# Layer 0: two more stage slots, the first four heads stacked apart, fetches behind the loop; layer 3: filler products and another order in the last batch

## The diff under test

- Position tiles have six stage slots: four where they were, and two in `sg`. The tiles made ahead of the loop stay the same (`EARLY` is the old `STAGE`).
- The stacks of batch 0 are loaded in two parts, heads 0 to 3 and heads 4 to 15, with a semaphore for each; the second part of the keys is issued behind the fourth store instead of the second.
- The fetches of `maskf`, `wg`, `wu` and `wd` move from the loop to behind it; `b1` and `bv1` move from step 23 to step 17.
- 16 instead of 8 constant products (`keep_busy`: ones times ones into a scores bank) stand ahead of the first position tile.
- In layer 3's last batch, constant products stand ahead of five waits of TensorE (3, 7, 2, 11 and 3 of them). The router's exponential goes ahead of both tanh on ScalarE in every batch: one round earlier in the last, at the head of its round in the others. In the last batch the coefficients go ahead of the gate on VectorE.

```diff
@@ -67,7 +67,7 @@
 LEFT_AT = {7: ("k0", 1, 0), 11: ("k0", 1, 1), 16: ("k2", 2, 0), 20: ("k2", 2, 1), 22: ("k2", 3, 0), 26: ("k2", 3, 1)}
-STAGE, SKEW = 4, 8
+STAGE, SKEW, SLOTS, EARLY = 6, 8, 4, 4
 SLICE8 = float(DH) ** -0.5
@@ -105,7 +105,7 @@
     first(0); m.append(("k0.0", "A")); first(1)
-    add("qer", STAGE + 1, "A")
+    add("qer", EARLY + 1, "A")
     m.extend((("v0.0", "V"), ("qer.5", "A"), ("qer.6", "A")))
@@ -166,8 +166,8 @@
         arenaB = sb("arenaB", [P, NB8])
-        stage = arenaB[:, 0:STAGE * 512].rearrange("p (n w) -> p n w", n=STAGE)
-        skewed = arenaB[:, STAGE * 512:(STAGE + SKEW) * 512].rearrange("p (n w) -> p n w", n=SKEW)
+        stage = arenaB[:, 0:SLOTS * 512].rearrange("p (n w) -> p n w", n=SLOTS)
+        skewed = arenaB[:, SLOTS * 512:(SLOTS + SKEW) * 512].rearrange("p (n w) -> p n w", n=SKEW)
         cwB = arenaA[:, 0:8192].rearrange("p (e t) -> p e t", e=E)
@@ -332,6 +332,7 @@
                                                       ("kp_stored", "qp_stored", "ks_loaded", "qs_loaded"))
+        qs_first, ks_first = sem("qs_first"), sem("ks_first")
         rel_stored = [sem(f"rel_stored{i}") for i in range(STAGE)]
@@ -372,6 +373,11 @@
+        def stage_slot(r):
+
+            i = r % STAGE
+            return stage[:, i, :] if i < SLOTS else sg[:, i - SLOTS, :]
+
         def rows_of(b):
@@ -441,19 +447,26 @@
+            def head_parts(b, first, rest):
+
+                return [(0, 4, first), (4, NH - 4, rest[b])] if b == 0 else [(0, NH, rest[b])]
+
             def stack_queries(n, b):
                 sp.wait_ge(qp_stored[b], 16 * (n + 1))
-                src = bass.AP(qpd.tensor, qpd[n, b].offset, [[NH * S, NPART * DH], [0, NPART], [1, NH * S]])
-                sp.dma_start(QS[:, b].rearrange("p h t -> p (h t)"), src).then_inc(qs_loaded[b], 16)
-
-            def stack_keys(n, b):
+                for h, heads, signal in head_parts(b, qs_first, qs_loaded):
+                    src = bass.AP(qpd.tensor, qpd[n, b].offset + h * S,
+                                  [[NH * S, NPART * DH], [0, NPART], [1, heads * S]])
+                    sp.dma_start(QS[:, b, h:h + heads].rearrange("p h t -> p (h t)"), src).then_inc(signal, 16)
+
+            def stack_keys(n, b, part=slice(None)):
                 sp.wait_ge(kp_stored[b], 16 * NPART * (n + 1))
-                for a in range(NPART):
-                    src = bass.AP(kpd.tensor, kpd[n, b].offset, [[NH * S, NPART * DH], [1, NH * S]])
-                    sp.dma_start(KS[NPART * DH * a:NPART * DH * (a + 1), b].rearrange("p h t -> p (h t)"), src) \
-                        .then_inc(ks_loaded[b], 16)
+                for h, heads, signal in head_parts(b, ks_first, ks_loaded)[part]:
+                    for a in range(NPART):
+                        src = bass.AP(kpd.tensor, kpd[n, b].offset + h * S, [[NH * S, NPART * DH], [1, heads * S]])
+                        sp.dma_start(KS[NPART * DH * a:NPART * DH * (a + 1), b, h:h + heads]
+                                     .rearrange("p h t -> p (h t)"), src).then_inc(signal, 16)
@@ -487,7 +500,7 @@
                 emptied(sp, f"qer.{r}")
-                sp.dma_start(relpos[r], stage[:, r % STAGE, :]).then_inc(rel_stored[r % STAGE], 16)
+                sp.dma_start(relpos[r], stage_slot(r)).then_inc(rel_stored[r % STAGE], 16)
@@ -501,11 +514,11 @@
                     store_rel(r)
-                if r == 1:
-                    stack_keys(0, 0)
-                if 1 <= r <= STAGE:
+                if r in (1, 3):
+                    stack_keys(0, 0, slice(0, 1) if r == 1 else slice(1, 2))
+                if 1 <= r <= EARLY:
                     load_rel(r - 1)
-                elif r >= STAGE + LAG:
+                elif r >= EARLY + LAG:
                     load_rel(r - LAG)
@@ -518,13 +531,9 @@
                         fetch(n, I[n])
-                if r == 23:
-                    for n in ("b1", "maskf"):
-                        fetch(n, I[n])
+                if r == 17:
+                    fetch("b1", I["b1"])
                     fetch("bv1", I["bv1"].partition_broadcast(P))
-                if r in (29, 30, 31):
-                    for n in (("wg",), ("wu",), ("wd",))[r - 29]:
-                        fetch(n, I[n])
             experts(0, 0)
@@ -533,7 +542,7 @@
                 store_keys(1, b)
-            for n in ("wq1", "wq2", "wv2", "wo2", "maski", "wr2", "gb1", "gb2"):
+            for n in ("wg", "wu", "wd", "wq1", "wq2", "wv2", "wo2", "maski", "wr2", "gb1", "gb2", "maskf"):
                 fetch(n, I[n])
@@ -747,7 +756,7 @@
                     act.wait_ge(rel_stored[r % STAGE], 16 * (r // STAGE))
-                take(f"qer.{r}", stage[:, r % STAGE, :])
+                take(f"qer.{r}", stage_slot(r))
@@ -809,6 +818,12 @@
                     nc.scalar.activation(xnT[:, rows_of(b)], bank[:, 0:S], ACT.Copy).then_inc(misc_emptied_a, 1)
+                for behind in (5, 6):
+                    b = _batch3(r, behind)
+                    if b is not None and (b == NB - 1) == (behind == 5):
+                        act.wait_ge(router_in, 2 + b + 1)
+                        c = slice(2 * b, 2 * b + 2)
+                        nc.scalar.activation(rw[:, 1, c], rw[:, 0, c], ACT.Exp).then_inc(router_exp, 1)
                 for k in range(2):
@@ -816,12 +831,6 @@
                             .then_inc(silu3, 1)
-                b = _batch3(r, 6)
-                if b is not None:
-                    act.wait_ge(router_in, 2 + b + 1)
-                    c = slice(2 * b, 2 * b + 2)
-                    nc.scalar.activation(rw[:, 1, c], rw[:, 0, c], ACT.Exp).then_inc(router_exp, 1)
-
             def latent_attention():
@@ -971,7 +980,7 @@
             keys_part1(kf, kparts, 0)
-            for r in range(STAGE + 1):
+            for r in range(EARLY + 1):
                 rel(r)
@@ -1307,8 +1316,11 @@
                 if b is not None:
+                    if b == NB - 1:
+                        latent_coefficients(b)
                     latent_gate(2 * b)
-                    latent_coefficients(b)
+                    if b < NB - 1:
+                        latent_coefficients(b)
                 b = _batch3(r, 7)
@@ -1746,7 +1758,9 @@
                 if h == 0 and t % 2 == 0:
-                    pe.wait_ge(qs_loaded[t // 2], 16)
+                    pe.wait_ge(qs_loaded[t // 2] if t else qs_first, 16)
+                if t == 0 and h == 4:
+                    pe.wait_ge(qs_loaded[0], 16)
                 bank = room(f"qer.{r}")
@@ -1758,8 +1772,11 @@
                 if layer in (0, 2) and h == 0 and t % 2 == 0:
-                    pe.wait_ge(ks_loaded[b], 16 * NPART * (1 + layer // 2))
-                    pe.wait_ge(qs_loaded[b], 16 * (1 + layer // 2))
+                    pe.wait_ge(ks_loaded[b] if t else ks_first, 16 * NPART * (1 + layer // 2))
+                    pe.wait_ge(qs_loaded[b] if t else qs_first, 16 * (1 + layer // 2))
+                if layer in (0, 2) and t == 0 and h == 4:
+                    pe.wait_ge(ks_loaded[0], 16 * NPART * (1 + layer // 2))
+                    pe.wait_ge(qs_loaded[0], 16 * (1 + layer // 2))
                 if u >= 2:
@@ -1870,6 +1887,7 @@
                 if b is not None:
+                    keep_busy(3 if b == NB - 1 else 0, SC[0])
                     bank = room(f"wo3.{b}")
@@ -1879,6 +1897,7 @@
                 if b is not None:
+                    keep_busy(7 if b == NB - 1 else 0, SC[0])
                     bank = room(f"ln9.{b}")
@@ -1886,6 +1905,7 @@
                 if b is not None:
+                    keep_busy(2 if b == NB - 1 else 0, SC[0])
                     bank = room(f"router3.{b}")
@@ -1902,6 +1922,7 @@
                 if b is not None:
+                    keep_busy(11 if b == NB - 1 else 0, SC[0])
                     bank = room(f"sT.{b}")
@@ -2058,9 +2080,9 @@
             first_queries(1)
-            keep_busy(8, SC[0])
+            keep_busy(16, SC[0])
             pe.wait_ge(es_ready, 1)
-            for r in range(STAGE + 1):
+            for r in range(EARLY + 1):
                 rel(r)
```

## What the kernel has to compute

```python
# layer 0, attention: 16 heads of 8; Er is a 256 x 8 table of relative positions
QEr  = einsum('bhsd,ld->bhsl', q, Er)
Srel = skew(QEr)            # pad one column on the left, reshape, drop the first row
QK   = einsum('bhsd,bhtd->bhst', q, k)
attn = softmax(where(causal, (QK + Srel) / sqrt(8), -inf))
out  = einsum('bhst,bhtd->bhsd', attn, v)
...
# layer 3, feed-forward behind the latent attention: 8 experts of rank 32, the best 2 per row
xn = layer_norm(x); logits = xn @ gate_w; coefficients = softmax(top 2 of logits)
h  = silu(xn @ Wu[e]) * (xn @ Wv[e]) * coefficient[e]
x  = x + tanh(gate) * sum over e of (h @ Wo[e])
```

## The kernel as it stood

| | before |
|---|---|
| median of 3 runs | 751.77 us (749.34 to 755.55) |
| profiled execution, its own time | 746.35 us |
| its span | 744.2 us |
| mean granted TensorE clock | 0.952 |
| TensorE busy | 674.9 us (91%) |
| VectorE, ScalarE busy | 529.5 us (71%), 417.1 us (56%) |
| moved by DMA | 63.59 MB |

### Its profile

How to read it: one execution, slowest core, us unless ns; L and a number is a source line. 1 busy time by engine, 2 the same in 40 slices (tenths; PEclk the granted TensorE clock), 3 DMA queues, 4 the chain that set the end, 5 groups by cost and what they waited for, 6 DMA issues and landing times.

```text
span 744.2 us, 13656 instructions
## 1 busy us (share of the span) xinstructions
PE 674.9 (91%) x4542; PEld 536.7 (72%) x4542; DVE 529.5 (71%) x1563; ACT 417.1 (56%) x907; POOL 198.0 (27%) x227
## 2 busy tenths in 40 slices
PE   6599899999999999987979999899999899999984
PEld 4398799877777887676968998766743477576762
DVE  6277689777899986498759997648758466656553
ACT  2576777376666763343146664478435576666640
POOL 3132232332444541110100000228624332233201
PEclk9588999989999999999979999899999999999997
DMA  4899998575322000000160002025031000000000
GB/s 131 244 311 284 282 336 284 147 167 164 137 71 71 2 0 29 0 2 0 27 173 2 1 1 79 15 82 202 17 89 25 1 2 2 1 9 2 8 2 15
DMA packets 45216, 63.59 MB, mean 85 GB/s; under 512 B 5955, under 2 KB 26523, under 8 KB 43995
## 3 DMA queue, kind: packets, MB, share of 16 engines
q1 hardware_dynamic: 45146, 62.72, 28.1%
HBM read 44.28 MB, written 16.32 MB: 81 GB/s over the span
## 4 chain that ended last, share of the span: by engine, by line
PE 61%; DVE 18%; issue 7%; ACT 6%; DMA 5%; SPq 2%; POOL 1%; DVEq 0%; POOLq 0%; ACTq 0%
PE ps L1802 9%; PE ps L1953 7%; PE ps L1954 6%; PE ps L1955 6%; PE ps L1783 6%; PE ps L1703 4%; DMA relpos<-arenaB 3%; PE ps L1835 3%; PE ps L1849 2%; DVE PT L1193 2%; PE ps L1768 2%; DVE Sx L1181 2%; DVE hl L1473 2%; DVE smin L1255 1%; PE ps L1901 1%
## 5 line engine op out<-in xcount | busy, mean ns | idle before, releaser
L759 ACT ACTIVATE PR<-Sx,smin 128x256 f32<-128x256 f32 (+1 forms) x264 | 102.3, 447 | 62.8 <-DVE smin L1181 61.1
L1802 PE MATMUL ps<-v,PT 128*128 128x96 f32 x768 | 104.1, 281 | 4.8 <-DVE PT L1193 4.6
L1802 PEld LDWEIGHTS ps<-v,PT 128*128 128x128 f32 x768 | 97.3, 199 | 8.0 <-DVE PT L1193 7.8
L1783 PE MATMUL ps<-in_front,PR 128*128 128x128 f32 x656 | 98.1, 281 | 1.5 <-ACT PT L793 0.8
L1783 PEld LDWEIGHTS ps<-in_front,PR 128*128 128x128 f32 x656 | 75.0, 144 | 14.5 <-issue 11.3
L642 POOL TENSOR_TENSOR wl<-ring,wh 128x256 fp32r<-128x256 f32 x64 | 57.4, 902 | 75.4 <-ACT wh L890 71.5
L1255 DVE TENSOR_REDUCE smin<-ps 128x1 f32<-128x512 f32 x64 | 41.2, 685 | 43.0 <-PE ps L1835 43.0
L786 ACT ACTIVATE PR<-ps,smin 128x512 f32<-128x512 f32 x64 | 43.4, 683 | 48.6 <-DVE smin L1255 41.1
L609 POOL TENSOR_TENSOR rstd<-veps,mhalf 128x4 f32<-128x4 f32 x16 | 16.7, 1045 | 201.5 <-DVE veps L1091 201.5
L1193 DVE COPY PT<-ps 128x512 f32<-128x512 f32 x100 | 68.6, 686 | 2.2 <-PE ps L1783 1.9
L1953 PE MATMUL ps<-xh,wh 128*128 128x512 f32 x160 | 65.0, 407 | 2.2 <-ACT PT L941 1.7
(11 more groups left out here) (321 smaller groups left out, 1402.0 us busy)
## 6 DMA issues: line engine op xcount, KB each, us to landing
relpos<-arenaB SPq DMA_DIRECT2D x48, 256.0 KB, 4.5
arenaB<-relpos SPq DMA_DIRECT2D x48, 256.0 KB, 4.1
arenaA<-cwd SPq DMA_DIRECT2D x16, 512.0 KB, 5.8
ring<-in_f_dram SPq DMA_DIRECT2D x24, 256.0 KB, 4.6
arenaA<-qpd SPq DMA_DIRECT2D x8, 576.0 KB
arenaA<-kpd SPq DMA_DIRECT2D x24, 192.0 KB
ring<-in_g_dram SPq DMA_DIRECT2D x16, 128.0 KB, 3.2
qpd<-ring SPq DMA_DIRECT2D x8, 192.0 KB, 3.8
```

What stands on the lines that cost most here:

```text
L759: ins = nc.scalar.activation(PR[:, u % 2, k * w:(k + 1) * w], Sx[:, u % 2, k * w:(k + 1) * w], ACT.Exp, bias=smin[:, u % 2, k:k + 1], scal ...
L1783: ins = nc.tensor.transpose(TP[u % 2][:, P * k:P * k + P], PR[:, u % 2, P * k:P * k + P], ident[:])
L1802: ins = nc.tensor.matmul(OB[grp % 2][:, 9 * hh:9 * hh + WIDE], pt, v9[:, a:a + WIDE], start=(jt == 0), stop=(jt == last))
```

## Measured

Run time went down by 1.4%.

The changed kernel takes 739.89 us (median; 737.77 to 742.61) against 750.83 us (749.34 to 755.55): ratio 0.9858, 95% interval 0.9819 to 0.9896, about 10.7 us off.

The account below looks back on a forecast made before the run. The prediction took layer 0's start to be bound by position tiles' round trip through memory, then DMA, and the last batch by a serial chain at low clock. 4 + 3.5 = 7.5 us off 751.8 gave 744.3; predicted 744.5 us, range 739 to 750.

Parts of the forecast that it names:

- The start comes 5 us earlier: Layer 0's front: six stage slots and the split key load were to start its loop 5 us earlier.
- two stores of 5.50 and 5.12 us: Layer 0's start: with four stage slots the chain of waits was said to sit on these stores, to 33.07 us.
- 4 us of it stay in layer 0: Layer 0: net front gain of 4 us, after part of the earlier start becomes waiting for transfers.
- The transfer limit: Layer 0, 80 to 110 us: DMA engines busy 0.98, so an earlier start partly becomes waiting for transfers.
- The last batch gives 3.5 us: End of layer 3: filler products and earlier exponential and coefficients, less filler delays, net 3.5 us.
- the order's 1.1 us: Last batch: exponential and coefficients ahead of the gate take 734.53 to 735.66 off the chain, 1.1 us.
- the clock 1.7 us on the up products and 1.3 us on the transposes and output products: Last batch: fillers at five waits should hold the clock at full, giving about these two savings.
- the two named places: Layer 0's front and the last batch at the end, where the change was said to act: 4 and 3.5 us.

## Looking back

### Why the prediction came out in its range, and which steps of it failed

Forecast: 744.5 us (739 to 750), from 4 us net in layer 0 and 3.5 us at the end. Measured: 739.89 us, ratio 0.9858. Direction and range held, the range by 0.9 us; the likeliest value was 4.6 us too high.

**The main cause.** No single part makes the 10.7 us; by the times there are three shares, of 4.3, 3.1 and some 4 us. The largest that is shown is layer 3's part: the kernel before with that part alone took 747.39 us, ratio 0.9943, 4.3 us (1.9 to 6.7). In the traces it is about 3 us in the last batch, from the transposes of its normalised rows to the end, and 0.8 us in layer 3's rounds. The second is the 8 more filler products in front: the kernel before with them alone took 745.11 us, ratio 0.9959, 3.1 us (1.3 to 4.8), of which 2.3 us lie in layer 2 in its trace (97.8 us against 100.1). The third is the rest of layer 0's parts: all of layer 0's parts undone together, the fillers among them, gave ratio 0.9951 against 0.9858, 7.0 us, so about 4 us are left beside the fillers' 3.1. That is an estimate from differences of timed ratios; by their intervals it can be anything from 0 to 8 us, and what slots, split and fetches each have in it is open.

**"The start comes 5 us earlier": nearly right in size, not in its reason.** TensorE works on layer 0's attention in 48 units. The minima of unit 2 start at 30.9 us instead of 34.8, 3.9 us. The second unit (unit 1) did wait for the other keys: it started at 30.0 us, before at 30.2. The forecast took two stores of 5.50 and 5.12 us for waits of a copy for its stage slot. Only the second was: the first released SyncE's next skewed load. With four slots in the changed kernel unit 2 started at 31.8 us, so the slots are worth 0.9 us of the start there, and with the stacks loaded whole at 32.6 us, 1.7 us (one trace each).

**"4 us of it stay in layer 0": not seen in the pair of traces, borne out only in the times.** In that pair unit 23 starts at 87.9 us before and 88.2 us after, and the first product of layer 0's experts at 148.7 and 149.1 us. The transfer limit that the forecast named takes the lead: with 576 KB of keys queued ahead, a store of 256 KB lands 7 us behind its issue and SyncE, whose queue is in order, issues nothing for 4 to 5 us. But that trace of before was a short one. In the four kernels traced with the old layer 0 (with 8 or 16 fillers) unit 23 started at 87.9, 90.6, 91.0 and 93.0 us and the experts at 148.7, 152.0, 153.1 and 154.3 us; in the four with the new slots, split and fetches (again with 8 or 16 fillers), at 87.3, 87.6, 88.2 and 89.9 us and at 149.1, 149.4, 149.9 and 151.1 us. The means are 2.4 and 2.1 us apart, the groups overlap, and a gain of 2 us is as far as the traces go. Undoing only the slots (741.94 us), the fetches (742.32) or the split stacks (743.83) left each ratio inside the others' intervals. Which of the three does it stays open.

**"The last batch gives 3.5 us": nearly right in size; the term that failed is the order's 1.1 us.** From the transposes of the normalised rows to the end it took 15.3 us before and 12.4 us after; the trace gives about 3 us. The forecast gave the clock 1.7 us on the up products and 1.3 us on the transposes and output products, and TensorE's rows give just that: the up products took 3.66 us by the timeline before and 1.96 us after, the transposes 1.10 and 0.64, the output products 2.06 and 1.14. The order of the small steps was to give 1.1 us on top. Without the fillers it did: VectorE's second gate began 1.13 us behind the tanh it needs before, 0.10 us there, and the stretch took 13.6 us. With the fillers the same wait is 0.89 us, so the order gives 0.2 us, and the fillers add 1.2 us to it and not 3. The two gains overlap and were added. (From VectorE's last step to the end of the span it took 2.7 us before and 3.1 after, which takes back 0.4 us.) VectorE in the changed kernel, with ScalarE's second tanh, which is ready first (timeline):

```profile
728.20 0.38 ACT L832 ACTIVATE qkf<-ps 128x256 f32<-128x256 f32 x1 [0.47 <-PE ps L1921]
...
728.56 0.17 DVE L1368 TENSOR_TENSOR cw<-oh 128x16 f32<-128x16 f32 x1
728.67 0.42 DVE L1354 SCALAR_TENSOR_TENSOR qkf<-qkf,ps 128x256 f32<-128x256 f32 x1
...
729.47 0.41 DVE L1354 SCALAR_TENSOR_TENSOR qkf<-qkf,ps 128x256 f32<-128x256 f32 x1
```

The tanh ends at 728.58 us, but VectorE has the coefficients until 728.73 and the first gate ahead, and begins the second at 729.47, 0.9 us late. Before, the first gate was done by 733.80 us, while TensorE was slow, and the second waited for exponential and coefficients alone.

**The step that failed: only the two named places were taken to change, and the fillers in front were given nothing.** The forecast's sum has no term for any stretch between them, neither for layer 2 nor for the rounds of layer 3, where the exponential's new place gives 0.8 us in every kernel that has it. Layer 2's attention took 99.3 to 100.4 us in the four kernels with 8 filler products in layer 0, and 96.8 to 98.1 us in the seven with 16, whatever else they had. In the four, the first store of layer 2's queries took 3.2 to 4.2 us until the load behind it could be issued; in the seven, 1.98 or 1.99 us. In the four, of which one is the changed kernel with 8 fillers for 16 (742.85 us, ratio 0.9894), a 16 KB instruction fetch runs among the store's packets (before: fetch at 368.1 us, store issued at 367.1); in the others it is past (after: 365.3 us, store at 367.1). TensorE has nothing to do in that time: it waited 4.03 us for the stacks before and 2.66 us with the fillers alone, and the clock was at its lower level for 10.2 us behind the wait instead of 6.8.

Why 8 products in front move a fetch 350 us later: each is 2 records of products and 2 of weight loads, and the fetch goes by TensorE's place in its program. When that fetch begins, TensorE has started 4118 such records before, 4113 with the fillers alone and 4105 in the changed kernel: nearly the same count, of which 32 are the new fillers, so it comes that much earlier in the work. In layer 2 it comes while 30 fillers run at 0.23 us each (6.86 us), so 8 products' worth of program is 1.8 us; the fetch moved from 0.9 us behind the store's issue to 1.2 us ahead of it, 2.1 us. The Trainium skill, page "Runtime: NRT & Kernel Launch", section "Instruction fetch mechanics", says that an engine's instructions are refilled in 16 KiB blocks of 256 by a DMA queue of their own. By that rule the trace agrees: 37 packets with 0.61 MB on the queue named q8, 16 KB each. The same section of the Trainium skill calls the cost "mostly hidden"; here TensorE does not wait for it, but a store that everyone waits for lands later, by 1.2 to 2.2 us. The Trainium skill, page "DMA: Bandwidth & Descriptors", section "Why a DMA increments its semaphore by 16 and not by 1", says that a transfer counts as landed only when each engine that takes part has posted; the thin rest of the store behind the fetch would fit that, but the trace does not tell which engine moved which packet.

### What to carry to other kernels

A change in the number of instructions can move the time of a stretch far behind it; where an unchanged stage differs by a few per cent, compare the landing of its first transfers and look for an instruction fetch among them before calling it scatter, and put fillers where a critical store is clear of one. A lead won at the start of a pipeline may last only to the first stretch that is full, here the transfers between units 16 and 23; look for that stretch before counting the lead, and trace more than one execution of a kernel that is bound by transfers. Where two engines hand over to each other in a serial tail, a faster clock on one and an earlier step on the other can be worth the same microsecond: here the earlier step gave 1.0 us at the lower clock and 0.2 us at the full one.

### What the runs showed of the hardware that was not expected

- One 16 KB instruction fetch of 0.9 to 1.5 us beside a 192 KB store stretches the time from the store's issue to the issue of the load that waits for it from 1.98 us to 3.23, 3.68, 3.81 and 4.20 us, in four kernels of four. Where the fetch is over before the store is issued, it stays at 1.98 or 1.99 us, in seven of seven.
- That wait costs more than its length: on the mean of these kernels 1.7 us more until the load is issued, and 2.5 us more in layer 2's attention, with the clock at its lower level for 10.2 us instead of 6.8 us.
- Without fillers in the last batch the clock fell in the middle of work and came back while TensorE did little: it was 0.50 from 727.4 to 730.7 us with TensorE busy 2.66 of 3.30 us, 1.00 from 730.8 to 734.1 us with 0.81 of 3.30 us busy, and 0.50 again behind. With the fillers it was 1.00 from 720 us to the end (12.56 of 17 us busy).
- The same layer 0 code reached its experts between 148.7 and 154.3 us in traces of four kernels, while layer 3's rounds took 132.2 us in all nine kernels with the exponential ahead, within 0.05 us of each other.
